# Two routed 16-expert layers: the routing of one 512-token chunk placed inside the expert units of another

## The edit

The 36 units of a layer stand in one fixed order over all chunks, written out instead of looped. The shared units of chunks 0 and 1 come first, the shared unit of chunk 2 before the pairs of chunk 1, and that of chunk 3 before the pairs of chunk 2. The layernorm, the router product, the softmax with its two largest, and the split and transposed weights of chunk c+1 are issued between units of chunk c, at the unit numbers in the tables. The router product now has the tokens as its stationary operand and the 16 router columns as the moving one, so that its result needs no transpose back. Normalised tokens, statistics and transposed tokens have a buffer for each chunk; the transposed weights, the product of Silu and up, and the output bank have two. VectorE forms the product of Silu and up ahead of its wait for the spread weights. A line of "..." marks what is left out; the steps `probabilities`, `chosen` and `parts` of VectorE hold the operations of the former `route`, in the same order.

```diff
+R_SHARED = 0
+R_ORDER = ([(0, 0), (1, 0)] + [(0, j) for j in range(1, UNITS)] + [(2, 0)] + [(1, j) for j in range(1, UNITS)] + [(3, 0)]
+           + [(2, j) for j in range(1, UNITS)] + [(3, j) for j in range(1, UNITS)])
+R_LAST = [R_ORDER.index((c, UNITS - 1)) for c in range(CHUNKS)]
...
+    LOGIT_AT, PARTS_AT, TRANSPOSE_AT = {3: 1, 11: 2, 20: 3}, {9: 1, 18: 2, 26: 3}, {6: 2, 15: 3}
+    SHIFT_AT, EXP_AT = {4: 1, 12: 2, 21: 3}, {6: 1, 14: 2, 23: 3}
...
-        K.r_logit_T = K.scratch(CHUNK)
...
+        chunks = lambda n: K.scratch(n * CHUNK).rearrange("p (r n) -> p r n", r=n)
+        K.r_silu, K.r_hidden, K.r_prod = chunks(2), chunks(2), chunks(2)
+        K.r_xn, K.r_xT = chunks(CHUNKS), chunks(CHUNKS)
...
-        K.r_parts_T = K.scratch(CHUNK // 2).bitcast(BF16)
+        K.r_parts_T = K.scratch(2 * CHUNK // 2).bitcast(BF16).rearrange("p (r n) -> p r n", r=2)
...
-        loop(pool, CHUNKS + 1, lambda k: ln_rstd(self.K, self.S, pool, k))
+        K, S, nc = self.K, self.S, self.K.nc
+        for c in range(CHUNKS):
+            pool.wait_ge(S.var_ready, c + 1)
+            nc.gpsimd.tensor_tensor(K.r_rstd[:, c], K.r_var[:, c], K.half[:, :], ALU.pow).then_inc(S.rstd_ready, 1)
...
-        route, spread_bank, out_bank = K.bank[1], K.bank[6], K.bank[7]
+        misc, spread_bank, out_bank = K.bank[0], K.bank[6], (K.bank[7], K.bank[1])
         rows = 3 * PART
-        def gate_up(c, j):
-            pe.wait_ge(S.hidden_ready, c * UNITS + j + 1)
+        def transpose(c):
+            pe.wait_ge(S.normed_ready, c + 1)
+            if c:
+                pe.wait_ge(S.logit_copied, c)
+            for t in range(CT):
+                i = nc.tensor.transpose(misc[:, t * P:(t + 1) * P], K.r_xn[:, c, t * P:(t + 1) * P], K.w.ident)
+            i.then_inc(S.normed_T_done, 1)
+        def logits(c):
+            pe.wait_ge(S.normed_T_ready, c + 1)
+            if c:
+                pe.wait_ge(S.parts_T_copied, c)
+            for t in range(CT):
+                i = nc.tensor.matmul(misc[:, t * R_E:(t + 1) * R_E], K.r_xT[:, c, t * P:(t + 1) * P], K.w.r_router, start=True, stop=True)
+            i.then_inc(S.logit_done, 1)
+        def parts(c):
+            pe.wait_ge(S.parts_ready, c + 1)
+            pe.wait_ge(S.logit_copied, c + 1)
+            pe.wait_ge(S.normed_T_ready, min(c + 2, CHUNKS))
+            for t in range(CT):
+                i = nc.tensor.transpose(misc.bitcast(BF16)[0:rows, t * P:(t + 1) * P],
...
+        def gate_up(n):
+            c, j = R_ORDER[n]
+            if n >= 2:
+                pe.wait_ge(S.hidden_ready, n - 1)
+            if j == R_SHARED:
+                pe.wait_ge(S.normed_T_ready, c + 1)
             wg = K.w.r_gate[:, (j - 1) * P:j * P] if j else K.w.r_sgate
             wu = K.w.r_up[:, (j - 1) * P:j * P] if j else K.w.r_sup
-            nc.tensor.matmul(K.bank[2 + j % 2], wg, K.xnT[:, :], start=True, stop=True)
...
+            nc.tensor.matmul(K.bank[2 + n % 2], wg, K.r_xT[:, c, :], start=True, stop=True)
+            nc.tensor.matmul(K.bank[4 + n % 2], wu, K.r_xT[:, c, :], start=True, stop=True).then_inc(S.gate_up_done, 1)
+        def spread_weights(n):
+            c, j = R_ORDER[n]
+            pe.wait_ge(S.hidden_ready, n)
+            pe.wait_ge(S.parts_T_copied, c + 1)
+            nc.tensor.matmul(spread_bank, K.r_sel[0:rows, j - 1, :], K.r_parts_T[0:rows, c % 2, :], start=True, stop=True)\
+                .then_inc(S.spread_done, 1)
+        def down(n):
+            c, j = R_ORDER[n]
+            pe.wait_ge(S.hidden_ready, n + 1)
+            if j == R_SHARED and c >= 2:
+                pe.wait_ge(S.out_used, c - 1)
             w = K.w.r_down[:, j - 1, :] if j else K.w.r_sdown
             for t in range(CT):
-                i = nc.tensor.matmul(out_bank[:, t * P:(t + 1) * P], K.r_hidden[:, j % 2, t * P:(t + 1) * P], w,
+                i = nc.tensor.matmul(out_bank[c % 2][:, t * P:(t + 1) * P], K.r_hidden[:, n % 2, t * P:(t + 1) * P], w,
                                      start=(j == 0 and t == 0), stop=(j == UNITS - 1), skip_group_check=True)
             i.then_inc(S.down_done, 1)
-        def body(c):
...
+        transpose(0)
+        logits(0)
+        gate_up(0)
+        transpose(1)
+        gate_up(1)
         pe.wait_ge(S.sel_ready, 1)
-        loop(pe, CHUNKS, body)
+        for n, (c, j) in enumerate(R_ORDER):
+            if j != R_SHARED and n > 2:
+                spread_weights(n)
+            if 1 <= n < len(R_ORDER) - 1:
+                gate_up(n + 1)
+            if n:
+                down(n - 1)
+            if n == 2:
+                parts(0)
+                spread_weights(2)
+            if n in self.LOGIT_AT:
+                logits(self.LOGIT_AT[n])
+            if n in self.TRANSPOSE_AT:
+                transpose(self.TRANSPOSE_AT[n])
+            if n in self.PARTS_AT:
+                parts(self.PARTS_AT[n])
+        down(len(R_ORDER) - 1)
...
-        def silu(c, j):
...
+        def normed_T(c):
+            act.wait_ge(S.normed_T_done, c + 1)
+            nc.scalar.activation(K.r_xT[:, c, :], K.bank[0], ACT.Copy).then_inc(S.normed_T_ready, 1)
+        def exp(c):
             act.wait_ge(S.shifted, c + 1)
             nc.scalar.activation(K.r_prob, K.r_logit, ACT.Exp).then_inc(S.exp_done, 1)
-            silu(c, 1)
+        def parts_T(c):
             act.wait_ge(S.parts_T_done, c + 1)
-            nc.scalar.activation(K.r_parts_T[0:3 * PART, :], K.bank[1].bitcast(BF16)[0:3 * PART, 0:CHUNK], ACT.Copy)\
+            nc.scalar.activation(K.r_parts_T[0:3 * PART, c % 2, :], K.bank[0].bitcast(BF16)[0:3 * PART, 0:CHUNK], ACT.Copy)\
                 .then_inc(S.parts_T_copied, 1)
-            for j in range(2, UNITS):
-                silu(c, j)
-        loop(act, CHUNKS, body)
+        def silu(n):
+            act.wait_ge(S.gate_up_done, n + 1)
+            if n >= 2:
+                act.wait_ge(S.hidden_ready, n - 1)
+            nc.scalar.activation(K.r_silu[:, n % 2, :], K.bank[2 + n % 2], ACT.Silu).then_inc(S.silu_ready, 1)
+        normed_T(0)
+        exp(0)
+        normed_T(1)
+        for n in range(len(R_ORDER)):
+            silu(n)
+            if n == 3:
+                parts_T(0)
+            if n in self.EXP_AT:
+                exp(self.EXP_AT[n])
+            if n - 1 in self.TRANSPOSE_AT:
+                normed_T(self.TRANSPOSE_AT[n - 1])
+            if n - 1 in self.PARTS_AT:
+                parts_T(self.PARTS_AT[n - 1])
...
-        def route(c):
+        def stats(c):
+            for t in range(CT):
+                ch(nc.vector.bn_stats(K.r_stats[:, c, t, :], K.x_tile(c, t)))
+            ch.settle()
+            for t in range(CT):
+                ch(nc.vector.bn_aggr(K.r_moments[:, c, t, :], K.r_stats[:, c, t, :]))
+            ch.settle()
+            nc.vector.tensor_scalar(K.r_var[:, c], K.r_moments[:, c, :, 1], EPS, None, ALU.add).then_inc(S.var_ready, 1)
+        def normalise(c):
+            dve.wait_ge(S.rstd_ready, c + 1)
+            for t in range(CT):
+                i = nc.vector.tensor_scalar(K.r_xn[:, c, t * P:(t + 1) * P], K.x_tile(c, t), K.r_moments[:, c, t, 0:1],
+                                            K.r_rstd[:, c, t:t + 1], ALU.subtract, ALU.mult)
+            i.then_inc(S.normed_ready, 1)
...
+        def shift(c):
             dve.wait_ge(S.logit_done, c + 1)
-            ch(nc.vector.tensor_copy(K.r_logit, K.bank[1][:, 0:CT * R_E].rearrange("p (t e) -> p t e", t=CT)))
-            ch.settle()
-            alone(K, dve)
+            ch(nc.vector.tensor_copy(K.r_logit, K.bank[0][:, 0:CT * R_E].rearrange("p (t e) -> p t e", t=CT)))
+            ch.settle()
+            dve.sem_inc(S.logit_copied, 1)
...
+                dve.wait_ge(S.parts_T_done, c)
...
+        def hidden(n):
+            c, j = R_ORDER[n]
+            dve.wait_ge(S.silu_ready, n + 1)
+            if j == R_SHARED:
+                if n >= 2:
+                    dve.wait_ge(S.down_done, n - 1)
+                nc.vector.tensor_tensor(K.r_hidden[:, n % 2, :], K.r_silu[:, n % 2, :], K.bank[4 + n % 2], ALU.mult).then_inc(S.hidden_ready, 1)
                 return
-            ch(nc.vector.tensor_tensor(K.r_prod, K.r_silu[:, j % 2, :], K.bank[4 + j % 2], ALU.mult))
...
+            dve.wait_ge(S.hidden_ready, n - 1)
+            ch(nc.vector.tensor_tensor(K.r_prod[:, n % 2, :], K.r_silu[:, n % 2, :], K.bank[4 + n % 2], ALU.mult))
+            ch.settle()
+            dve.wait_ge(S.spread_done, sum(k != R_SHARED for _, k in R_ORDER[:n + 1]))
+            dve.wait_ge(S.down_done, n - 1)
+            nc.vector.tensor_tensor(K.r_hidden[:, n % 2, :], K.r_prod[:, n % 2, :], K.bank[6], ALU.mult).then_inc(S.hidden_ready, 1)
+        def finish(c):
+            dve.wait_ge(S.down_done, R_LAST[c] + 1)
+            nc.vector.scalar_tensor_tensor(out=K.x_chunk(c), in0=K.bank[1 if c % 2 else 7], scalar=0.5, in1=K.x_chunk(c),
                                            op0=ALU.mult, op1=ALU.add).then_inc(S.out_used, 1)
```

(85 more changed lines are left out.)

## What the kernel has to compute

```python
def _layernorm(x, axis=-1, eps=1e-05):
    m = jnp.mean(x, axis=axis, keepdims=True)
    v = jnp.var(x, axis=axis, keepdims=True)
    return (x - m) / jnp.sqrt(v + eps)
...
    def _L1_ffn_ref(x, Wr, Wg, Wu, Wd, Sg, Su, Sd):
...
        shared = jax.nn.silu(xf @ Sg) * (xf @ Su) @ Sd
        probs = jax.nn.softmax(xf @ Wr, axis=-1)
        topk_p, topk_i = jax.lax.top_k(probs, K)
...
        cw = jnp.zeros((T, n_exp), x.dtype).at[jnp.arange(T)[:, None], topk_i].add(topk_p)

        def step(acc, ew):
            wg, wu, wd, c = ew
            y = jax.nn.silu(xf @ wg) * (xf @ wu) @ wd
            return (acc + y * c[:, None], None)
...
    x = x + 0.5 * _L1_ffn_ref(_layernorm(x, axis=-1), L1_ffn_Wr, L1_ffn_Wg, L1_ffn_Wu, L1_ffn_Wd, L1_ffn_Sg, L1_ffn_Su, L1_ffn_Sd)
    x = x + _L1_attn_ref(_layernorm(x, axis=-1), L1_attn_beta, L1_attn_Wq, L1_attn_bq, L1_attn_Wk, L1_attn_bk, L1_attn_Wv, L1_attn_bv, L1_attn_Wo, L1_attn_bo)
    x = x + 0.5 * _L1_ffn_ref(_layernorm(x, axis=-1), L1_ffn_Wr, L1_ffn_Wg, L1_ffn_Wu, L1_ffn_Wd, L1_ffn_Sg, L1_ffn_Su, L1_ffn_Sd)
```

## Baseline

| | |
|---|---|
| median of 3 runs | 2228.6 us (2228.57 to 2230.88) |
| the profiled execution's own time | 2233.79 us |
| span of its trace | 2232.0 us |
| busy: PE, DVE, ACT, POOL | 1662.2, 1278.7, 918.1, 289.7 us |
| mean granted TensorE clock, share of full speed | 0.849 |
| DMA, mean over the span | 27 GB/s |

### Profiler output for the unedited kernel

The page is one execution under the profiler, slowest core; times in us unless marked ns, Lnnn a source line. Parts: engine busy times, 40 slices in busy tenths (PEclk is TensorE's granted clock), DMA queues, the critical chain, the costliest instruction groups (busy, mean ns, idle before and its releaser), DMA issues. The chain is left out here.

```text
span 2232.0 us, 29962 instructions
## 1 busy us (share of the span) xinstructions
PE 1662.2 (74%) x9515; PEld 1042.0 (47%) x9515; DVE 1278.7 (57%) x2857; ACT 918.1 (41%) x2009; POOL 289.7 (13%) x332
## 2 busy tenths in 40 slices
PE   4884899995883884578844487784567598999967
PEld 3883688874881542244533355463334121222224
DVE  5334545555333555445577676686755686878813
ACT  1661344431661333223211155361122276878862
POOL 3332000003332000000000000000002021222120
PEclk9996999995896997579966798897777598999988
DMA  8320000000320000000000000000000312220000
GB/s 328 98 59 16 1 1 1 1 1 12 100 57 18 0 0 0 0 1 0 0 0 0 0 1 1 0 0 0 0 0 28 99 37 72 53 52 7 2 1 19
DMA packets 47110, 59.76 MB, mean 27 GB/s; under 512 B 4688, under 2 KB 41616, under 8 KB 44688
## 3 DMA queue, kind: packets, MB, share of 16 engines
q1 hardware_dynamic: 42896, 49.87, 7.6%
q0 software_dynamic: 4096, 8.40, 1.3%
HBM read 34.33 MB, written 17.63 MB: 23 GB/s over the span
## 5 line engine op out<-in xcount | busy, mean ns | idle before, releaser
L2545 DVE TENSOR_REDUCE scratch<-psum 128x1 f32<-128x1024 f32 x256 | 300.5, 1219 | 86.0 <-PE psum L2368 86.0
L2505 ACT ACTIVATE scratch<-psum 128x512 f32<-128x512 f32 x512 | 273.0, 599 | 68.1 <-PE psum L2396 67.2
L141 POOL TENSOR_TENSOR ln_rstd<-ln_var_eps,minus_half 128x4 f32<-128x4 f32 x48 | 50.1, 1044 | 1065.0 <-DVE ln_var_eps L132 968.8
L2396 PE MATMUL psum<-w_moe,scratch 75*128 75x512 bf16 x512 | 165.0, 395 | 12.9 <-DMA w_moe<-dense_max 9.1
L159 PE MATMUL psum<-w_const,normed 128*128 128x128 f32 x136 | 30.8, 368 | 191.0 <-DVE normed L1464 99.6
L2409 PE MATMUL psum<-scratch 128*32 128x512 f32 x1024 | 139.9, 619 | 0.7 <-ACT scratch L2505 0.7
L2396 PEld LDWEIGHTS psum<-w_moe,scratch 75*128 75x128 bf16 x512 | 39.9, 98 | 186.4 <-ACT scratch L2505 128.1
L420 ACT ACTIVATE scratch<-psum,w_moe 128x128 f32<-128x128 f32 x368 | 105.5, 369 | 41.9 <-PE psum L347 41.7
L159 PEld LDWEIGHTS psum<-w_const,normed 128*128 128x128 f32 x136 | 20.9, 186 | 203.7 <-DVE normed L1464 95.5
L169 ACT ACTIVATE normed_T<-psum 128x512 f32<-128x512 f32 x32 | 19.1, 596 | 229.6 <-PE psum L159 229.6
L2367 PE MATMUL psum<-scratch,w_moe 64*128 64x512 bf16 x256 | 91.9, 413 | 24.9 <-DVE scratch L2545 13.0
(11 more groups left out here) (347 smaller groups left out, 3603.9 us busy)
## 6 DMA issues: line engine op xcount, KB each, us to landing
moe_out<-scratch SPq DMA_DIRECT2D x8, 512.0 KB, 3.8
dense_parts<-scratch SPq DMA_DIRECT2D x8, 384.0 KB, 3.6
w_moe<-dense_parts SPq DMA_DIRECT2D x16, 192.0 KB
scratch<-dense_parts SPq DMA_DIRECT2D x16, 192.0 KB
moe_slots<-residual SPq DMA_DIRECT2D x2, 1472.0 KB, 15.2
w_window<-in_window SPq DMA_DIRECT2D x1, 2372.5 KB, 14.6
w_routed<-in_routed SPq DMA_DIRECT2D x1, 2248.0 KB, 18.9
w_moe<-in_moe SPq DMA_DIRECT2D x1, 2133.0 KB, 9.3
```

Source lines behind the costliest of these rows:

```text
L2396: nc.tensor.matmul(K.bank[4 + e % 3], K.e_key[rows, n, h, kt * P:(kt + 1) * P], K.e_query[rows, n, h, half * CHUNK:(half + 1) * CHUNK], st ...
L2505: nc.scalar.activation(K.e_prob[:, g % 2, h, :], K.bank[4 + (QUAD * g + h) % 3], ACT.Exp, scale=E_D ** -0.5)\
L2545: nc.vector.tensor_reduce(K.e_max[:, w % 2, column:column + 1], K.psum[:, 2 * (at % 2) * CHUNK:2 * (at % 2 + 1) * CHUNK], AXX, ALU.max, ne ...
```

## A guess before measuring

TensorE's own work was to bound each chunk at 26.5 us, 10.0 less than before. Three boundaries per layer gave 30 less 2, 56 us in two layers, 2172; predicted 2173 us, with 2160 to 2192 holding it 8 times in 10.

## Measured

The kernel now needs 3.2% less time.

| | before | changed |
|---|---|---|
| median of the runs taken side by side | 2229.57 us (4 runs) | 2160.32 us (2155.51 to 2160.80, 4 runs) |
| ratio, with its 95% interval | | 0.9684 (0.9667 to 0.9701) |
| the profiled execution's own time, and its span | 2233.79, 2232.0 us | 2159.89, 2158.1 us |

The kernel became 69.3 us faster; 56 had been forecast. The mechanism is the one foretold, but the layers gained more than the sum had in it, and some 4 us of the difference lie outside them.

The account below looks back on a forecast made before the run.

Parts of the forecast that it names:

- the routing chain no longer stands between the chunks: At chunk boundaries: with the next chunk's routing inside the units, a chunk costs TensorE's own work, 10.0 us less than now.
- a clock of 0.83: Granted clock the prediction gave for a chunk's first 12.27 us, where TensorE waits 3.45 us on VectorE and 0.69 on ScalarE.
- the price of a chunk: Per chunk on TensorE: eight units 22.6 us, shared unit about 2.5, transposes and router product about 1.4; 26.5 us against 36.57.
- the others keep up: Per chunk: VectorE and ScalarE would be busy some 18 and 12 us, below TensorE's 26.5 us.
- strongest way to a slower kernel: Units with extras take 4 us or more, losing 10 us per chunk and 2 per head: about 2233 us; slower by over 0.2%: 0.03.
- the term for the layer's head and end: Layer's head: first routing stays exposed, about even or 1 to 3 us worse; drain unchanged; 2 us taken off per layer.
- three boundaries of 10.0 us: Between the chunks of each layer: the saving falls on three boundaries, 30 us per layer before 2 are taken off.

## Review

### Why the gain was larger than predicted

**The main cause of the outcome, as predicted: the routing chain no longer stands between the chunks.** Before, every chunk of 512 tokens began with a stretch of some 12 us on the way to its routing weights in which TensorE stood idle for 4.8 us (0.69, 3.45 and 0.69), after 0.70 us of waiting at the end of the chunk before. Behind the last of these waits its clock was at the lower level (granted 0.50), which cost the next units 1.5 us more. The prediction gave this stretch a clock of 0.83, which is the mean of 20 us: it was 1.00 and 0.96 up to the long wait. With the chain's steps issued inside the previous chunk's units, a chunk takes 26.75 us instead of 36.35 on average, and inside the layer TensorE is busy without a gap at the full clock. With the order alone undone, and everything else of the change kept, the kernel took 2214.6 us against 2160.3: the order is worth 54 of the 69 us.

**Right: the price of a chunk.** The prediction built it from TensorE's work alone: eight pair units of 2.83 us, a shared unit of about 2.5 and 1.4 for the inserted pieces, 26.5 us. The measured 26.75 us are 8 times 2.83, and 4.1 for the rest, where 3.9 had been put; the next chunk, with no transpose of tokens to place, took 26.48. The pieces are in the trace: the unit with the router product takes 3.64 us, 0.81 more than the plain one, the one with the transpose 3.27 us, 0.44 more.

**Right: the others keep up.** VectorE and ScalarE were held to have time for the extra steps, since their busy times per chunk stayed below 26.5 us. VectorE was busy 76.5 of the layer's 120.7 us. Even with VectorE's 0.69 us product of Silu and up put back behind its wait in every pair unit, the chunks stayed at 26.76 us and the kernel at 2159.2 us. The prediction's strongest way to a slower kernel had units with extra steps take 4 us or more, held back by VectorE's steps and by ScalarE's two table loads around Exp. They did not: the longest pair unit between 742.71 and 769.46 us is the one of 3.64 us, and what lengthens it is TensorE's own router product. ScalarE's timeline in the changed kernel, around one Exp:

```profile
727.38 0.60 ACT L1222 ACTIVATE scratch<-psum 128x512 f32<-128x512 f32 x1 [2.23 <-PE psum L1156]
728.00 1.28 ACT L1211 ACT_TABLE_LOAD   x1
729.29 0.26 ACT L1211 ACTIVATE scratch<-scratch 128x64 f32<-128x64 f32 x1
729.57 1.28 ACT L1222 ACT_TABLE_LOAD   x1
730.86 0.60 ACT L1222 ACTIVATE scratch<-psum 128x512 f32<-128x512 f32 x1
```

From one Silu to the next it is 3.48 us, more than a unit's 2.83, and ScalarE's idle time in the neighbouring units (2.23 us before the first Silu) takes that up. The Trainium skill, on the page "ScalarE: Activation LUTs", section "What ACT_TABLE_LOAD costs", gives 1283 ns for the load, as the trace does, and 1380 ns of drain on top. By that figure two switches would take 5.3 us, an estimate. Here the load begins 0.02 us behind the Silu before it and Exp 0.01 us behind the load, so no such pause is seen; the measurement decides.

**Wrong: the term for the layer's head and end.** The prediction counted three boundaries of 10.0 us in each layer and took off 2 us, holding that the first chunk's exposed routing would cost 1 to 3 us more and the end nothing: 28 a layer, 56 in all. The layers gave 33.0 and 32.3 us. The boundaries gave slightly less than forecast: 28.8 us in each layer, by the average chunk of 36.35 us before (the 36.57 us it used were one chunk's) against 26.75. The rest, 4.2 us in the first layer and 3.5 in the second where -2 had been put, is the mis-sized term, some 12 us too low in both. The first spread product indeed comes 1.8 us later behind the layer's start (22.1 against 20.3 us), as feared. But by then TensorE has done four gate and up products and two down products instead of two and one, and that work is missing from what follows; the sum charged for the longer head and never credited the work in it. The ends of the chunks show where the gain comes out: chunk 0 ends 3.5 us later behind the layer's start than before (47.45 against 43.95 us), and the last chunk, whose shared unit and routing are done by then, takes 19.36 us. First the end of chunk 0 before, then the four ends in the changed kernel:

```profile
741.27 0.69 DVE L1251 SCALAR_TENSOR_TENSOR residual<-psum,residual 128x512 f32 x1 [1.37 <-PE psum L1115]
```

```profile
742.91 0.69 DVE L1326 SCALAR_TENSOR_TENSOR residual<-psum,residual 128x512 f32<-128x512 f32 x1 [2.13 <-PE psum L1174]
769.66 0.69 DVE L1326 SCALAR_TENSOR_TENSOR residual<-psum,residual 128x512 f32<-128x512 f32 x1 [2.13 <-PE psum L1174]
796.14 0.69 DVE L1326 SCALAR_TENSOR_TENSOR residual<-psum,residual 128x512 f32<-128x512 f32 x1 [1.68 <-PE psum L1174]
815.50 0.69 DVE L1326 SCALAR_TENSOR_TENSOR residual<-psum,residual 128x512 f32<-128x512 f32 x1 [1.25 <-PE psum L1174]
```

At the end, from the last spread product to the end of the layer, it is 3.29 us instead of 3.96, where the prediction had no change.

**Not told apart in the prediction: the parts that came with the order.** It spoke of the change as its order alone, though its price of a chunk holds all parts together. With the order undone, the written-out code, the new router form, the VectorE product ahead of its wait and the moved preparations kept 10.4 us of the layers' 65.2 (and 14.8 to 15 us of the time). Single parts put into the kernel before gave less: the VectorE product alone 3.75 us in the layers, the router form alone 1.0, and no measurable change of the time. Some 5.6 us of the 10.4 belong to parts not run alone, or to parts acting together; that stays open. Nor do the parts add to the order: in the changed kernel the early product was worth 1.5 us in the layers and nothing measurable in the time, since TensorE has other work there while VectorE makes the product.

**Open: about 4 us outside the layers.** Of the 13 us between forecast and result, 9 lie in the layers. The medians differ by 69.3 us, the layers by 65.2; the other 4 us are not explained by anything above. The profiled execution of before was itself 4 us slower than the median of its kind, which explains why the spans differ by 73.9. The part of the span outside the two layers has the same work in all eight kernels, yet measures 1912.8 to 1924.4 us, and not in step with the change: 1912.9 with the early product alone, 1919.3 with the first layer changed alone, 1915.7 in the changed kernel. Most of the spread lies behind the second layer: that stretch took 1119.0 us before, 1113.1 in the changed kernel and 1108.0 with the early product alone. It was not traced to a cause.

### What to carry to other kernels

Where the pace inside a loop is set by one engine and each pass begins with a chain through the others, price the pass at that engine's own work, units and inserted pieces. Here, with the other engines' busy time per pass below it, spreading the chain over the previous pass came within 0.3 us of that price, and making the shared units a chunk earlier or later changed nothing that could be measured. In the head of such a pipeline count both sides: how much later the first unit starts and how much of the later work is done by then. And shortening a step of a chain pays only if the next step isn't queued behind something else: the router product in the form that needs no transpose back, put alone into the kernel before, gave nothing, as Exp stood behind a Silu that waited for TensorE.

### What the runs showed of the hardware

Before, TensorE's granted clock was 0.96 in the 5.8 us in which it worked for 2.4 and began its long wait, and 0.50 in the 3.8 us of steady work right behind that wait. The gate product of the same shape took 1.92 us there, 1.37 in the next unit and 1.02 at full clock. This cost 5.0 us in the first layer, against 27.8 us of idle time.

ScalarE switched tables with no pause over 0.02 us besides the 1.28 us of the load itself, and Copy needed no load between Silus: the copy of the transposed tokens at 731.53 us follows a Silu directly. Below is that row, from the timeline of the changed kernel.

```profile
731.53 0.60 ACT L1207 ACTIVATE scratch<-psum 128x512 f32<-128x512 f32 x1
```
